# Attention and feed-forward block: values' product in the second half of wabs, transposes of u ahead of the up product, queries' split alone in abank

## The diff under test

From the step after the weights are rounded (head 6 on), the values' product goes to `obank`, columns 512 to 767 of `wabs`, and is counted by a new semaphore `o_copied`; only heads 0 to 5 still use `abank`. The transposes of `u` go to columns 768 to 1023 of `wabs`, those of "h" to `obank`; both are issued ahead of the up product instead of behind it (u) or behind the values (h). As these tiles share one half of `wabs`, the transposes wait until the values of the step before were copied out, and the values wait until this step's `u` (and `h`) was copied out. In later steps with a query split the values are no longer put at the end of the step, and the second subtraction and the third copy move behind the fourth score product and exponential. ScalarE's pass that makes the layer-normed tile `y` and its copy of "h" change places with the exponentials. The DMAs of the maxima stay on ScalarE's queue, as before.

```diff
@@ -155,9 +155,9 @@
         up_ps = ps("up_ps", [P, IB])
         abank = ps("abank", [P, 512])
         wabs = ps("wabs", [P, CH])
-        down_ps, fbank = wabs[:, 0:E], wabs[:, 512:1024]
+        down_ps, obank = wabs[:, 0:E], wabs[:, 512:768]
         abank_bf = abank[:, :].bitcast(BF16)
-        fbank_bf = fbank.bitcast(BF16)
+        fbank_bf, hbank_bf = wabs[:, 768:1024].bitcast(BF16), obank.bitcast(BF16)
         wbank = [gate_ps[:, :].bitcast(BF16), up_ps[:, :].bitcast(BF16)]
 
 
@@ -245,6 +245,7 @@
         out_done = sem("out_done")
         out_stored = sem("out_stored")
         abank_read = sem("abank_read")
+        o_copied = sem("o_copied")
         fbank_read = sem("fbank_read")
         w_loaded = [sem(f"w_loaded{i}") for i in range(3)]
 
@@ -298,11 +299,20 @@
                     return [("o", 4 * b + 2 * half + c) for c in range(NC)]
             return [None, None]
 
-        def in_q(uses):
-
-            return uses[0] is not None and uses[0][0] == "q"
-
-
+        def in_q(s):
+
+            uses, g = extra_uses(s), stage(s, LAG_PV)
+            return g is not None and uses[0] is not None and uses[0][0] == "q" and pv_early(g)
+
+        def values_last(s):
+
+            return in_q(s) or stage(s, 0) is None
+
+
+
+        def pv_early(g):
+
+            return g + LAG_PV <= W_STEPS[-1] + 2
 
         s_bank, s_before, in_bank = {}, {}, {}
         for s in range(FIRST, LAST):
@@ -318,10 +328,12 @@
         a_order, f_order = [], []
         for s in range(FIRST, LAST):
             extra = extra_uses(s)
-            a_order += [extra[0], ("pv", stage(s, LAG_PV)), extra[1]]
+            g = stage(s, LAG_PV)
+            a_order += [extra[0], ("pv", g) if g is not None and pv_early(g) else None, extra[1]]
             f_order += [("u", stage(s, LAG_DOWN)), ("h", tile(s, LAG_HT))]
-        a_order = [use for use in a_order if use and use[1] is not None]
+        a_order = [use for use in a_order if use]
         f_order = [use for use in f_order if use[1] is not None]
+        EARLY = sum(use[0] == "pv" for use in a_order)
         a_read = {use: n + 1 for n, use in enumerate(a_order)}
         f_read = {use: n + 1 for n, use in enumerate(f_order)}
 
@@ -517,7 +529,10 @@
                     act.wait_ge(pv_done, g + 1)
                     if g >= KV:
                         act.wait_ge(o_transposed, 4 * (g // KV - 1) + 2 * (g % KV // 4) + 2)
-                    sc.activation(oT[:, g % KV, :], abank[:, 0:S], ACT.Copy).then_inc(abank_read, 1)
+                    if pv_early(g):
+                        sc.activation(oT[:, g % KV, :], abank[:, 0:S], ACT.Copy).then_inc(abank_read, 1)
+                    else:
+                        sc.activation(oT[:, g % KV, :], obank, ACT.Copy).then_inc(o_copied, 1)
 
             def extra(use):
 
@@ -564,13 +579,22 @@
                 v = stage(s, LAG_DOWN)
                 if v is not None:
                     act.wait_ge(u_transposed, v + 1)
+                    if tile(s, LAG_HT) is not None:
+                        act.wait_ge(h_transposed, tile(s, LAG_HT) + 1)
                     if v >= 2:
                         act.wait_ge(down_done, v - 1)
                     sc.activation(uT[:, v % 2].rearrange("p c i -> p (c i)"), fbank_bf[:, 0:IB], ACT.Copy).then_inc(fbank_read, 1)
+                t = tile(s, LAG_HT)
+                if t is not None:
+                    act.wait_ge(h_transposed, t + 1)
+                    if t >= 2:
+                        act.wait_ge(up_ready, NB * (t - 1))
+                    sc.activation(hT[:, t % 2].rearrange("p c i -> p (c i)"), hbank_bf[:, 0:E], ACT.Copy).then_inc(fbank_read, 1)
                 q_term(uses[0], 1)
                 exps(s, 2)
-                q_term(uses[0], 2)
-                if not in_q(uses):
+                if in_q(s):
+                    q_term(uses[0], 2)
+                if not values_last(s):
                     attended(s)
                 n = chunk(s, 3)
                 if n is not None:
@@ -582,21 +606,19 @@
                     else:
                         sc.activation(wd[:, k % 2 * 8:k % 2 * 8 + 8, k // 2 * P:k // 2 * P + P],
                                       wbank[n % 2].rearrange("p (c i) -> p c i", c=8), ACT.Copy).then_inc(w_placed, 1)
+                exps(s, 3)
+                if values_last(s) and not in_q(s):
+                    attended(s)
                 t = tile(s, LAG_LN2)
                 if t is not None:
                     act.wait_ge(l2_shift, t + 1)
                     act.wait_ge(y8_done, t)
                     sc.activation(y, xr[:, t // NC, t % NC], ACT.Identity, bias=shift2[:, t % NC:t % NC + 1],
                                   scale=rstd2[:, t % NC:t % NC + 1]).then_inc(l2_done, 1)
-                t = tile(s, LAG_HT)
-                if t is not None:
-                    act.wait_ge(h_transposed, t + 1)
-                    if t >= 2:
-                        act.wait_ge(up_ready, NB * (t - 1))
-                    sc.activation(hT[:, t % 2].rearrange("p c i -> p (c i)"), fbank_bf[:, 0:E], ACT.Copy).then_inc(fbank_read, 1)
-                exps(s, 3)
-                if in_q(uses):
+                if in_q(s):
                     attended(s)
+                else:
+                    q_term(uses[0], 2)
                 extra(uses[1])
                 b = early(s, LAG_LN)
                 if b is not None:
@@ -868,7 +890,10 @@
                     last.then_inc(m_transposed, 1)
                 if kind == "o":
                     b, half, c = i // 4, i // 2 % 2, i % 2
-                    pe.wait_ge(abank_read, max(a_read[use] - 1, a_read["pv", KV * b + 4 * half + 3]))
+                    pe.wait_ge(abank_read, a_read[use] - 1)
+                    g = KV * b + 4 * half + 3
+                    if not pv_early(g):
+                        pe.wait_ge(o_copied, g + 1 - EARLY)
                     for j in range(4):
                         last = te.transpose(abank[:, j * P:j * P + P], oT[:, 4 * half + j, c * P:c * P + P], identf[:, :])
                     last.then_inc(o_transposed, 1)
@@ -888,12 +913,28 @@
                 if g is not None:
                     pe.wait_ge(exp_done, 4 * g + 4)
                     pe.wait_ge(va_set, NC * (g // KV + 1))
-                    pe.wait_ge(abank_read, a_read["pv", g] - 1)
+                    if pv_early(g):
+                        pe.wait_ge(abank_read, a_read["pv", g] - 1)
+                    else:
+                        pe.wait_ge(fbank_read, f_before(s + 1))
+                    if g == EARLY:
+                        pe.wait_ge(w_rounded, NCHUNK)
+                    if g > EARLY:
+                        pe.wait_ge(o_copied, g - EARLY)
+                    home = abank[:, 0:S] if pv_early(g) else obank
                     for tc in range(NC):
                         for j in range(G):
-                            last = te.matmul(abank[32 * j:32 * j + 32, 0:S], va[:, g // KV % 4, tc, g % KV, :],
+                            last = te.matmul(home[32 * j:32 * j + 32, :], va[:, g // KV % 4, tc, g % KV, :],
                                              pt[g % 2][:, tc, j * S:j * S + S], start=(tc == 0), stop=(tc == NC - 1))
                     last.then_inc(pv_done, 1)
+
+            def f_before(s):
+
+                return sum(stage(r, LAG_DOWN) is not None for r in range(FIRST, s)) + sum(tile(r, LAG_HT) is not None for r in range(FIRST, s))
+
+            def late_values(s):
+
+                return max(0, min(s - LAG_PV, STEPS) - EARLY)
 
             for s in range(FIRST, LAST):
                 uses = extra_uses(s)
@@ -911,34 +952,41 @@
                 extra(uses[0])
                 exp_scores(s, 1)
                 max_scores(s, 1)
+                vd = stage(s, LAG_DOWN)
+                if vd is not None:
+                    pe.wait_ge(uq_done, vd + 1)
+                    pe.wait_ge(fbank_read, f_before(s))
+                    pe.wait_ge(o_copied, late_values(s))
+                    for j in range(IB // P):
+                        last = te.transpose(fbank_bf[:, j * P:(j + 1) * P], uq[:, j * P:(j + 1) * P], ident[:, :])
+                    last.then_inc(u_transposed, 1)
+                tn = tile(s, LAG_HT)
+                if tn is not None:
+                    pe.wait_ge(yq_done, tn + 1)
+                    pe.wait_ge(fbank_read, f_before(s))
+                    pe.wait_ge(o_copied, late_values(s))
+                    for j in range(EC):
+                        last = te.transpose(hbank_bf[:, j * P:j * P + P], yq[:, j * P:j * P + P], ident[:, :])
+                    last.then_inc(h_transposed, 1)
                 if vf is not None:
                     pe.wait_ge(u_done, vf)
                     for c in range(EC):
                         last = te.matmul(up_ps[:, :], hT[:, t % 2, c, :], wT[:, 1, c * I + col:c * I + col + IB],
                                          start=(c == 0), stop=(c == EC - 1))
                     last.then_inc(up_ready, 1)
```

(23 more changed lines are left out.)

## The computation

```python
def _L0_xattn_ref(q, k, v):            # H, KV, D, G = 32, 8, 16, 4
    scores = jnp.einsum('bkgsd,bktd->bkgst', qh, kh) / scale
    weights = jax.nn.softmax(scores, axis=-1)
    out = jnp.einsum('bkgst,bktd->bkgsd', weights, vh)
    ...
def _mx_linear(x, w):                   # blocks of 32 share an exponent
    return jnp.einsum('bsh,oh->bso', _q_act(x), _q_w(w))
def _L0_ffn_ref(x, w_gate, w_up, w_down):
    gate = _mx_linear(x, w_gate)
    up = _mx_linear(x, w_up)
    inter = jax.nn.silu(gate) * up
    return _mx_linear(inter, w_down)
x = x + _L0_xattn_ref(_layernorm(x), ctx_512, ctx_512)     # x: (8, 256, 512)
x = x + _L0_ffn_ref(_layernorm(x), w_gate, w_up, w_down)   # 512 -> 2048 -> 512
```

## The kernel as it stood

| | before |
|---|---|
| time, median of 3 runs | 597.12 us (597.02 to 599.36) |
| profiled execution | 599.83 us, span 597.7 us |
| VectorE (DVE) busy | 510.4 us (85%) |
| TensorE (PE) busy | 465.2 us (78%) |
| ScalarE (ACT) busy | 365.8 us (61%) |
| GpSimd (POOL) busy | 335.5 us (56%) |
| mean granted TensorE clock | 0.978 of full speed |

### One profiled run, no edit

One profiled execution on the slowest core, in us unless ns is written; L12 is line 12 of the kernel. 1 busy time (PEld: TensorE's weight loads), 2 busy tenths in 40 slices (PEclk: granted clock), 3 DMA queues, 4 the chain that ended last, 5 costly groups with the idle time before them and its releaser, 6 DMA issues. The chain is left out here.

```text
span 597.7 us, 10405 instructions
## 1 busy us (share of the span) xinstructions
PE 465.2 (78%) x3293; PEld 238.2 (40%) x3344; DVE 510.4 (85%) x1001; ACT 365.8 (61%) x659; POOL 335.5 (56%) x364
## 2 busy tenths in 40 slices
PE   0425465477867889998998989889988999996875
PEld 0223233233333345454544545444544544442332
DVE  5997999998967599889989988988899986788884
ACT  7645444368768557766876776656666677753331
POOL 5785666665523065645555663745455475676674
PEclk9999999998899899999999999998999999999896
DMA  6396997523951923564291519146350000000000
GB/s 225 134 179 172 207 190 177 132 72 62 128 70 39 138 39 55 55 120 64 46 120 57 72 26 139 37 39 57 41 75 2 19 23 1 20 19 0 18 19 36
DMA packets 61877, 46.68 MB, mean 78 GB/s; under 512 B 3712, under 2 KB 52608, under 8 KB 61824
## 3 DMA queue, kind: packets, MB, share of 16 engines
q1 hardware_dynamic: 53264, 32.12, 35.1%
q10 hardware_dynamic: 8560, 13.90, 8.1%
HBM read 33.55 MB, written 12.06 MB: 76 GB/s over the span
## 5 line engine op out<-in xcount | busy, mean ns | idle before, releaser
L645 DVE TENSOR_REDUCE nm<-scores 128x2 f32<-128x512 f32 x256 | 173.0, 682 | 37.5 <-PE scores L826 36.3
L496 ACT ACTIVATE pt<-scores 128x512 f32<-128x512 f32 x256 | 151.1, 595 | 41.4 <-PE scores L844 38.7
L408 POOL TENSOR_TENSOR ffn<-ffn,u_inv 128x512 fp8e4<-128x512 f32 x64 | 67.2, 1049 | 119.9 <-DVE u_inv L631 119.5
L826 PE MATMUL scores<-kT,qT 96*128 96x256 bf16 x512 | 108.7, 302 | 32.4 <-ACT pt L496 23.0
L844 PE MATMUL scores<-qT,kT 99*128 99x512 bf16 x256 | 100.7, 394 | 3.3 <-DVE nm L645 1.9
L450 POOL TENSOR_TENSOR ffn<-ffn,u_exp 128x512 bf16<-128x512 fp8e4 x64 | 67.3, 1051 | 28.2 <-DVE ffn L713 28.2
L826 PEld LDWEIGHTS scores<-kT,qT 96*128 96x128 bf16 x512 | 50.1, 106 | 79.1 <-ACT pt L496 36.3
L417 POOL TENSOR_TENSOR ffn<-ffn,wscale 128x1024 bf16<-128x1024 bf16 x24 | 45.7, 1902 | 53.7 <-DVE ffn L705 53.7
L950 PE MATMUL wabs<-wT,ffn 128*128 128x512 bf16 x239 | 65.0, 387 | 11.1 <-ACT ffn L569 10.2
L894 PE MATMUL abank<-pt,va 128*32 128x256 f32 x1024 | 71.1, 397 | 1.3 <-ACT qTs L507 0.9
L908 PE MATMUL gate_ps<-wT,ffn 128*128 128x512 bf16 x239 | 64.3, 388 | 2.4 <-DVE ffn L760 1.3
(11 more groups left out here) (82 smaller groups left out, 742.9 us busy)
## 6 DMA issues: line engine op xcount, KB each, us to landing
qT<-q_scratch SPq DMA_DIRECT2D x96, 128.0 KB, 5.7
q_scratch<-qTs SPq DMA_DIRECT2D x8, 960.0 KB, 9.5
xr<-in_x SPq DMA_DIRECT2D x8, 512.0 KB, 8.4
out<-xr SPq DMA_DIRECT2D x16, 256.0 KB, 2.3
xr<-in_L_ffn_w_gate ACTq DMA_DIRECT2D x6, 512.0 KB, 4.3
kT<-q_scratch SPq DMA_DIRECT2D x48, 64.0 KB, 6.4
xr<-in_L_ffn_w_up ACTq DMA_DIRECT2D x5, 512.0 KB, 8.4
xr<-in_L_ffn_w_down ACTq DMA_DIRECT2D x5, 512.0 KB, 5.0
```

Source lines behind the costliest of these rows:

```text
L408: gp.tensor_tensor(blocks(u8), blocks(u[v % 2]), spread(u_inv[:, :]), ALU.mult, saturate=False).then_inc(u8_done, 1)
L496: sc.activation(pt[g % 2][:, tc, hp * 512:hp * 512 + 512], s_bank["exp", 4 * g + n][:, :], ACT.Exp, scale=float(D) ** -0.5).then_inc(exp_d ...
L645: ve.tensor_reduce(nm[:, b % 2, c, h:h + 2], scores, AX.X, ALU.max, negate=True).then_inc(max_done, 1)
L826: last = te.matmul(s_bank["max", 4 * g + n][:, j * S:j * S + S], qT[b % 2][0:KROWS, G * kv + 2 * hp + j, c * P:c * P + P], kT[b % 3][0:KRO ...
```

## A guess before measuring

TensorE was taken as nearest to full (24.5 us idle from 200 to 500 us), with VectorE close behind. About 9 us of its waits on ScalarE return, perhaps 1 us goes in the tail: 8 us off, 589 us, range 579 to 600.

## Timing with the edit

Change in run time: +2.0%.

The changed kernel takes 610.13 us (607.90 to 612.21, 4 runs) against 597.56 us before (597.02 to 599.36, 4 runs): ratio 1.0204, 95% interval 1.0159 to 1.025. It is slower, by 1.6 to 2.5%, where 589 us had been forecast.

A forecast was written before the change was run, and what follows sets the result against it.

The forecast's parts named there:

- The early transposes reach ScalarE sooner, and its 18.4 us of waiting for them go: Full pipeline: transposes ahead of up reach ScalarE about a product earlier, so most of its 18.4 us wait should go.
- the 8 forecast for the whole: Whole kernel: the forecast's net sum, 8 us off, giving 589 us; faster by over 0.5% with chance 0.65.
- TensorE's waits on ScalarE, 17.7 + 5.2 us, come back at 40%, 9 us: Full pipeline: of at most 22.9 us waiting for an exponential and the query split's copy, about 40% returns, 9 us.
- In the tail the up product stands behind the transposes of h, 1 us: Tail: up waits behind the transposes of h, which waited 0.78 us and take 0.38, perhaps 1 us lost in all.
- The other side: Some 50 full steps: values' waits and the later y pass cost 0.2 us each, nothing gained, 607 us; slower, chance 0.19.
- The y pass: Full steps: standing behind the exponential, it holds VectorE's block maximum; shares the 0.2 us a step with the values' wait.

## Afterwards

### Why the prediction was wrong

**The main cause.** The values' product in the half of `wabs` that the transposes also use has to wait, in every step, until ScalarE has copied u (and h) out. With the values put back into their old tile (and with them the old order of the split steps) and the early transposes kept, the kernel took 596.7 us instead of 610.1 (597.6 before the change): 13 us, as much as the whole loss. The wait costs in two places. One is the tail, the pipeline steps from 64 on, which have no row maxima and are short (121.2 us before, 129.0 with the change). There the copy of u is the last thing ready: with the tail's order all as before but the values in the half bank it took 131.1 us, and 120.9 with the values in abank. The other is the full pipeline, in the one step of eight in which the transposed maxima are sent. ScalarE is held 1.8 us there by issuing three DMAs, its copy of u is late, and the values wait 0.30 us more behind a stall of 1.6 us. In five of the seven such steps from step 17 on the granted clock was then 0.5. In step 33 the values' product took 1.84 us instead of 1.07, and four of the five such steps of the full pipeline, 33, 41, 49 and 57, took 8.3 to 8.6 us instead of 6.3. That the wait and the clock are two terms is seen in the changed kernel with only the tail's transposes put back behind the up product: two of these four steps kept full clock there and took 6.7 us, the other two 8.3.

How much of the tail's 7.8 us in the changed kernel itself is the shared bank stays open. With the values in abank and the early transposes kept, the tail took 125.3 us, 3.7 less. But only 0.7 of that lies in steps 64 to 74, which have a values' product, and half clock fell in different steps of the two traces (78 and 82 with the change, 74 and 77 without the half bank).

**What was forecast, step by step.**

- *The early transposes reach ScalarE sooner, and its 18.4 us of waiting for them go.* Right: no such wait is left in the list of waits of the full pipeline. Their value is real but small: with the values in abank everywhere, so that the early transposes and ScalarE's new order are what is left of the change, the kernel is at 0.995 of before (0.992 to 0.998), some 3 us, not the 8 forecast for the whole. In its trace steps 24 to 63 are 5.1 us shorter (1.1 of it a half-clock stretch that only the trace before has), and the tail is 4.1 longer. With the half bank in place they are worth 11 us (620.7 us with all transposes behind up, 609.8 with only the tail's), since they bring forward the copy that the values wait for. They mostly pay for the half bank.
- *TensorE's waits on ScalarE, 17.7 + 5.2 us, come back at 40%, 9 us.* This is the step that failed, and it decides the sign. It took the waits to be removed and put the new one, of the values for ScalarE's copy of u, at nothing in the sum. ScalarE's waits for scores and values rose by 22.8 us in the stretch in which the 18.4 went: the engines traded one wait for another. The split steps did become shorter by about 1.9 us in each batch of eight steps (7.2 and 7.0 us to 6.2 and 6.2), and the steps with the maxima, at 2.0 to 2.3 us more, took it back. With these DMAs issued by SyncE in both kernels, so that nothing is taken back there, the change is 5.3 us ahead in steps 24 to 63, not 9.
- *In the tail the up product stands behind the transposes of h, 1 us.* Mis-sized: the tail lost 7.8 us. The sum looked at h, once in four steps, and priced one such step where the tail has five; the transposes of u stand ahead of up in every step, and their wait for GpSimd went from 4.7 to 12.8 us. But that order is not the whole: putting it back alone returned nothing (609.8 us), because the later transposes then made the values wait for the copy of u. Both had to go for the tail to return to 120.9 us. With the values in abank alone, 4.1 of the 7.8 us remained.
- *The other side: values that wait for the copies of u and h, 0.2 us in each of some 50 full steps, 607 us.* The values' wait was the right mechanism, but it was spread evenly over the full steps. It fell on the tail and on one step in eight, and there mostly through the clock, which the sum did not have at all; that 607 us came close to 610 is luck. The y pass, named with it, cost nothing that shows: VectorE waited 1.7 us for it before and 1.6 after, from 200 to 480 us.

**What the runs do not settle.** Which of the seven steps with maxima falls to half clock varies between the traces: five in the changed kernel, two to four in its variants that keep the half bank in the full pipeline and the DMAs on ScalarE, one with the values in abank everywhere, none before and none with the DMAs on SyncE (but there, with the change and without, the step behind the first of them, step 18, ran at half clock for 3.4 us). The runs show that taking out either the wait (values in abank) or the hold (DMAs on SyncE) keeps the clock up in nearly all of them; they do not show why the same 0.30 us of waiting was followed by half clock in one step and by full clock in another. In steps 17 to 23 the changed kernel lost 3.0 us in one such stretch at half clock; of the three variants with the same code there (those that differ in the tail alone), one lost 3.9 us and the other two 0.4 and 0.2.

No run keeps the half bank and leaves out the waits. The Trainium skill, page PSUM — Partial Sum Buffer, section PSUM bank collisions raise a hardware error, says that TensorE writing and ScalarE reading the same bank on the same partitions at once raises a collision error, in different columns too, and that the reader mostly gets wrong data; no run here shows such a collision, since all kernels keep the waits.

### What to carry to other kernels

In these kernels two tiles that share a bank wait for each other's readers. Before moving a product into the free half of a bank, list who must have read the other half first, and ask in which steps that reader is late. Here that was the step in which ScalarE issues DMAs, so moving DMA issue to SyncE was worth 15 us with the shared bank and 5 without it. Removing an engine's wait is a gain only if what it waits for next was not just as late; price a new dependency in the stage with the shortest steps, not in the average one.

### What the runs showed of the hardware

- A short extra wait went with a fall of TensorE's clock. Behind a stall of 1.6 us it kept full clock in step 33 (a step in which ScalarE issues the maxima's DMAs) before; with 0.30 us of waiting more the granted clock was 0.50 from there, and the step took 2.0 us more. It need not fall: in step 25 of the same trace a stall of 1.97 us and the same 0.30 us were followed by full clock, and in the kernel with only the tail's transposes put back step 33 had its 0.30 us and kept full clock.
- Half clock cost nothing where VectorE was the bound: in the profiled execution after the change the clock was at half from 60 to 130 us, and each of the pipeline steps that lie there (2 to 10) took as long as before, at full clock, to within 0.03 us, with VectorE busy 69.3 of those 70 us in both.
- Three small DMA issues held ScalarE 1.8 to 1.9 us in every eighth step of the kernel before (1.81 to 1.89), and up to 2.3 us in single steps of the other kernels. In step 33 the exponential behind them started 1.9 us after ScalarE's work before them had ended.
